# Two kinds of 128x128 transpose moved from DMA to TensorE in a fused attention and feed-forward kernel

## The chip, the cores and the metric

The kernel runs on one core of a Trainium2 chip. The metric is the device time of one execution in microseconds (us); the figure given for a kernel is the median of its runs.

## The reference: what is computed

128 blocks `x[b]` of 128 tokens by 256 features pass through two gated cross-attention layers and two gated feed-forward layers. Both attentions have 16 heads of 16 features and read the same 128 context tokens of the block; the second one has projections and a mask. Cut to what matters:

```
x = x + tanh(g_xattn[0]) * attention(layernorm(x), ctx, ctx)            # pass A
x = x + tanh(g_ffn[0])   * fp8_linear(layernorm(x))                     # pass A
x = x + tanh(g_xattn[1]) * masked_attention(layernorm(x) Wq, ctx Wk, ctx Wv) Wo   # pass B
x = x + tanh(g_ffn[1])   * ternary_linear(fake_quant(layernorm(x)))     # pass B (statistics), pass C
```

The fake quantization needs the largest value over all blocks, so the last layer is a pass of its own.

## The kernel before

**Three passes.** All of `x` stays in SBUF (tile `X`). Pass A walks over the 128 blocks, then pass B, then pass C over pairs of blocks. A and B overlap for some steps at the hand-over. Each engine has its own instruction stream, written out by hand with semaphores; the stage of each block that a step `i` works on is given by `live(off)`, true when block `i + off` exists. There is no planner: an engine runs its list in order, and a wait holds all that stands behind it on that engine.

**Attention in two score products.** Scores are computed transposed or not, twice, so that no probability matrix has to be transposed. First `max_mm` (L999) puts q·k into the PSUM tiles `bank_max`, with queries on the partitions, and VectorE's `max_of` (L793) takes the negative row maximum of 8 heads at a time into `a_nmax`. GpSimd's `top_of_shift` (L438, L440) splits that maximum into a bf16 part and a bf16 remainder and writes them to `sh`, 128 queries by 4x128 columns, of which few hold values. `sh` must then stand with queries on the free dimension: that is the transpose to `sh_T`. Two steps later `exp_mm` (L1003) computes the scores again, transposed, into `bank_exp`, and `add_shift` (L994) adds the shift with two matmuls of 32 rows of ones by `sh_T`. ScalarE's `exp_of` (L552) makes `probs`. TensorE's `weigh` (L1008) multiplies them with V into `bank_o`, ScalarE copies that out (`attn_copy`, L549), and `attn_transposes` (L987) turns it back.

**Order on TensorE in a step of pass A.** `fill_a(i, 0)`: `add_shift` of block `i-2`, then `max_mm` of block `i` and `exp_mm` of block `i-2` in turns; `attn_transposes` of block `i-3`; transposes of `xn` and `ctx` of block `i+1` (L1048, L1052); on odd steps from 9 the fp8 layer's product L1059; `fill_a(i, 1)`, the other halves; `weigh` with the first half of the probabilities; on even steps the transposes L1075; `weigh` with the second half.

**Order on TensorE in a step of pass B.** `fill_b(i, 0)`; `attn_transposes`; `project_pair` (L1134); the V projection (L1147); `fill_b(i, 1)`; `weigh`; the transposes L1163 and L1172; `weigh`; the output projection (L1191). Here the mask is added by seeding the banks: VectorE writes `mask_b` to `bank_max` (`max_seed`, L854), ScalarE writes the transposed mask `mask_T` to `bank_exp` (`exp_seed`, L601).

**The transposes of the change.** SyncE's queue issues a DMA transpose `sh` to `sh_T` for every block in both passes, and one of `mask_b` to `mask_T` for every block of pass B, each after a wait for its source:

```python
sp.wait_ge(a_shift_made, i + 1)
sp.dma_start(sh_T[k % 2].rearrange("p (b t) -> p b t", b=4), sh, transpose=True)\
  .then_inc(sh_T_in[k % 2], 16)
```

TensorE waits for it (`sh_T_landed`) ahead of `add_shift`, GpSimd ahead of the next `top_of_shift`, and ScalarE (`mask_T_landed`) ahead of the second `exp_seed` of a step. The same queue also issues the loads of `ctx`, `x` and the mask.

Of the kernel before, what the change touches and what calls it, by code (L numbers as in the profile page):

```python
# [13 lines left out]
P = 128  # L14
# [24 lines left out]
def build(nc, x, ctx, mask, g_xattn, g_ffn, f8_kernel, in_scale, kernel_scale, f8_bias,  # L39
# [12 lines left out]
    with stack:  # L52
# [133 lines left out]
        sh_T_in = [sem(f"sh_T_in{n}") for n in range(2)]  # L186
        mask_T_in = [sem(f"mask_T_in{n}") for n in range(2)]
# [12 lines left out]
        a_shift_made = sem("a_shift_made")  # L200
        a_scores = sem("a_scores")
# [38 lines left out]
        b_shift_made = sem("b_shift_made")  # L240
        b_exp_seeded = sem("b_exp_seeded")
# [71 lines left out]
        def sh_T_landed(b, again):  # L313
            return sh_T_in[b % 2], 16 * (again * NB // 2 + b // 2 + 1)

        def mask_T_landed(b):
            return mask_T_in[b % 2], 16 * (b // 2 + 1)

# [17 lines left out]
        def _(sp):  # L336
# [16 lines left out]
            def step_a(i, k, live):  # L353
                if i == 13:
                    sp.wait_ge(tern_made, 1)
                if live(3):
                    if live(-1):
                        sp.wait_ge(a_v_made, i)
                    sp.dma_start(a_ctx[(k + 3) % RING], ctx_d[:, i + 3, :]).then_inc(ctx_in[(k + 3) % RING], 16)
                if live(7):  # L360
                    sp.dma_start(xs(i + 7), x_d[:, i + 7, :]).then_inc(x_in[(k + 7) % UNROLL], 16)
                if live(0):
                    sp.wait_ge(a_in_out, i + 1)
                    sp.dma_start(out_d[:, i, :], U[k % RING][:, DC:2 * DC, :].rearrange("p c t -> p (c t)"))\
                      .then_inc(ctx_T_out[k % RING], 16)
                    sp.wait_ge(a_shift_made, i + 1)
                    sp.dma_start(sh_T[k % 2].rearrange("p (b t) -> p b t", b=4), sh, transpose=True)\
                      .then_inc(sh_T_in[k % 2], 16)

            def step_b(i, k, live):  # L370
                if live(4):
                    if i < 0:
                        sp.wait_ge(a_v_made, NB + i + 1)
                        sp.wait_ge(*ctx_T_landed(NB + i))
                    else:
                        sp.wait_ge(b_v_proj, i + 1)
# [5 lines left out]
                if live(0):  # L382
                    sp.wait_ge(b_mask_made, i + 1)
                    if live(-2):
                        sp.wait_ge(b_exp_seeded, 2 * i - 2)
                    sp.dma_start(mask_T[k % 2], mask_b[k % RING], transpose=True).then_inc(mask_T_in[k % 2], 16)
                    sp.wait_ge(b_shift_made, i + 1)
                    if live(-2):
                        sp.wait_ge(b_scores, 2 * i - 2)
                    sp.dma_start(sh_T[k % 2].rearrange("p (b t) -> p b t", b=4), sh, transpose=True)\  # L390
                      .then_inc(sh_T_in[k % 2], 16)
# [16 lines left out]
        def _(pool):  # L408
# [33 lines left out]
            def step_a(i, k, live):  # L442
# [37 lines left out]
            def step_b(i, k, live):  # L480
# [38 lines left out]
                if live(0):  # L519
                    if live(-1):  # L520
                        pool.wait_ge(*sh_T_landed(i - 1, 1))
                    else:
                        pool.wait_ge(*sh_T_landed(NB - 1, 0))
                    pool.wait_ge(b_max_made, i + 1)
                    top_of_shift(k % 2).then_inc(b_shift_made, 1)
# [11 lines left out]
        def _(act):  # L537
# [21 lines left out]
            def step_a(i, k, live):  # L559
# [45 lines left out]
            def step_b(i, k, live):  # L605
# [32 lines left out]
                if live(-1):  # L638
                    act.wait_ge(*mask_T_landed(i - 1))
                    if live(-2):  # L640
                        act.wait_ge(b_probs_made, 2 * (i - 2) + 2)
                    exp_seed((k + 1) % 2).then_inc(b_exp_seeded, 1)
# [309 lines left out]
        def _(pe):  # L952
# [30 lines left out]
            def attn_transposes(ctx_of=None):  # L983
                for g in range(G):
                    if ctx_of is not None and g >= 2:
                        pe.wait_ge(*ctx_landed(ctx_of + g - 2, 1))
# [3 lines left out]
            def add_shift(n, ring, start, masked=0):  # L990
                for r in (2 * (1 - n), 2 * (1 - n) + 1):
                    if r == 3 and masked:
                        pe.wait_ge(a_masked, masked)
# [18 lines left out]
            def fill_a(i, n, k, live):  # L1012
# [3 lines left out]
                if live(-2):  # L1016
                    if n == 1:
                        pe.wait_ge(a_probs_made, 2 * (i - 2) + 1)
                    else:
                        pe.wait_ge(*sh_T_landed(i - 2, 0))  # L1020
                    add_shift(n, k % 2, True, i + 1 if live(0) and n == 0 else 0)
# [16 lines left out]
            def step_a(i, k, live):  # L1038
# [5 lines left out]
                if live(1):  # L1044
# [9 lines left out]
                    last.then_inc(a_in_Td, 1)  # L1054
                if odd and live(-9):
# [7 lines left out]
                if live(-2):  # L1063
                    if live(-3):
                        pe.wait_ge(a_attn_normed, i - 2)
                    if not live(0):
                        pe.wait_ge(a_v_made, i - 1)
                if live(-2):
                    for c in range(DC):
                        for j in range(HG):  # L1070
                            weigh((k + 2) % RING, 1, c, j)
# [13 lines left out]
            def fill_b(i, n, k, live):  # L1085
# [16 lines left out]
                if live(-2):  # L1102
                    if n == 0:
                        pe.wait_ge(*sh_T_landed(i - 2, 1))
                    add_shift(n, k % 2, False).then_inc(b_scores, 1)

            def step_b(i, k, live):
# [8 lines left out]
                if live(-2) and not live(2):  # L1116
                    pe.wait_ge(b_shift_made, i - 1)
                fill_b(i, 0, k, live)
                if live(-3):
                    pe.wait_ge(b_attn_out, i - 2)  # L1120
                    attn_transposes(i + 1 if odd and live(1) else None).then_inc(b_attn_back, 1)
                elif odd and live(1):
                    for b in range(1, 3):
                        pe.wait_ge(*ctx_landed(i + b, 1))
# [3 lines left out]
                def project_pair(w, src):  # L1128

                    for n in range(DC):  # L1130
                        for c in range(DC):
                            if n == 1 and c == 0 and live(-1):
                                pe.wait_ge(b_shift_made, i)
# [16 lines left out]
                fill_b(i, 1, k, live)  # L1150
                if live(-2):
                    if live(-3):
                        pe.wait_ge(b_attn_normed, i - 2)
                    for c in range(DC):
                        for j in range(HG):
                            if live(4) and c == 0 and j == 2:
# [85 lines left out]
```

## Time and profile before

| | |
|---|---|
| median of 3 runs | 2017.72 us (2017.0 to 2018.26) |
| profiled execution, its own time | 2017.72 us |
| its span | 2015.9 us |
| granted TensorE clock, mean | 0.977 |
| TensorE busy | 1867.5 us (93%) |
| VectorE busy | 1805.5 us (90%) |
| ScalarE busy | 1518.5 us (75%) |
| GpSimd busy | 1348.0 us (67%) |
| DMA, share of 16 engines | 25.1% |

By the 25 us stretches, setup lasts to about 62 us, pass A to about 750 us, the hand-over to about 810 us, pass B to about 1900 us and pass C to the end. Shares over the whole span mix these passes, which have different limits; rows are to be read pass by pass. A TensorE row's duration includes the latency of the pipeline, so the distance between the starts of neighbours says what an instruction costs the engine.

### The profile page before, as it was taken

How to read it: one execution, taken by the hardware profiler on the slowest of the kernel's cores; microseconds unless marked ns; L12 is line 12 of the kernel's file. 1: busy time of each engine (PE TensorE's matmuls, PEld its weight loads, DVE VectorE, ACT ScalarE, POOL GpSimd, SP SyncE). 2: the span in 40 equal slices, each digit the busy share in tenths (PEclk: the TensorE clock that was granted, in tenths of full speed). 3: DMA queues.
4: the chain of work that ended last, by engine and by line, in shares of the span. 5: the costliest groups of instructions: out<-in, count | busy, mean ns of one | idle time of the engine just before them, and what ended most of it. 6: DMA issues, size and time to landing. Idle time of an engine off the chain costs nothing.

```text
span 2015.9 us, 56029 instructions
## 1 busy us (share of the span) xinstructions
PE 1867.5 (93%) x22560; PEld 1299.4 (64%) x22560; DVE 1805.5 (90%) x3446; ACT 1518.5 (75%) x2375; POOL 1348.0 (67%) x2676
## 2 busy tenths in 40 slices
PE   3899999899999987999999999999999999999678
PEld 2566666666666665677677777776777777776354
DVE  4799999999999997899999999999999999998489
ACT  1688888888888884777777777777777777777489
POOL 2699999999999984466666666666666666665400
PEclk7899999999999998999999999999999999999789
DMA  2333333333333321112111111111121111211045
GB/s 74 93 96 96 96 98 97 96 96 98 101 96 97 97 78 26 43 42 42 45 45 44 44 45 43 44 45 43 43 43 45 45 43 45 42 43 38 10 144 191
DMA packets 273797, 135.61 MB, mean 67 GB/s; under 512 B 173184, under 2 KB 273536, under 8 KB 273536
## 3 DMA queue, kind: packets, MB, share of 16 engines
q1 hardware_dynamic: 273536, 132.03, 25.1%
q8 instruction: 176, 2.88, 0.6%
q14 instruction: 85, 0.70, 0.1%
HBM read 60.63 MB, written 33.55 MB: 47 GB/s over the span
## 4 chain that ended last, share of the span: by engine, by line
PE 55%; DVE 5%; ACT 0%; POOL 0%; POOLq 0%; issue 0%; DVEq 0%
PE bank_max L999 13%; PE bank_t L1134 11%; PE bank_o L1008 7%; PE bank_m L1191 7%; PE bank_m L1147 5%; PE bank_o L987 4%; PE bank_exp L994 3%; PE bank_t L1163 2%; DVE X L942 2%; PE bank_t L1172 1%; DVE U L938 1%; DVE probs L945 1%; PE bank_exp L1003 1%; DVE bank_max L854 0%; DVE a_nmax L793 0%; ACT probs L552 0%
## 5 line engine op out<-in xcount | busy, mean ns | idle before, releaser
L552 ACT ACTIVATE probs<-bank_exp 128x1024 f32<-128x1024 f32 x512 | 524.3, 1024 | 340.3 <-PE bank_exp L994 245.0
L793 DVE TENSOR_REDUCE a_nmax<-bank_max 128x8 f32<-128x1024 f32 x512 | 623.9, 1219 | 60.8 <-PE bank_max L999 58.7
L1003 PE MATMUL bank_exp<-UM,U 32*128 32x256 f32 x4096 | 558.4, 390 | 3.4 <-ACT bank_exp L601 3.4
L1008 PE MATMUL bank_o<-probs,V 128*17 128x128 f32 x8192 | 325.6, 277 | 41.8 <-ACT probs L552 40.0
L1003 PEld LDWEIGHTS bank_exp<-UM,U 32*128 32x128 f32 x4096 | 360.4, 185 | 5.3 <-issue 4.8
L854 DVE CAST bank_max<-mask_b 128x1024 f32<-128x1024 bf16 x256 | 314.3, 1228 | 17.8 <-DVE a_nmax L793 0.5
L1008 PEld LDWEIGHTS bank_o<-probs,V 128*17 128x17 f32 x8192 | 180.6, 97 | 196.1 <-ACT probs L552 96.1
L999 PE MATMUL bank_max<-UM,U 32*128 32x256 f32 x2048 | 295.5, 406 | 5.5 <-DVE a_nmax L793 3.2
L999 PE MATMUL bank_max<-UM 32*128 32x256 f32 x2048 | 290.2, 400 | 7.8 <-DVE bank_max L854 7.8
L601 ACT ACTIVATE bank_exp<-sh_T 128x1024 f32<-128x1024 bf16 x256 | 262.6, 1026 | 4.3
L505 POOL TENSOR_SCALAR UM<-U,heads_eo 128x256 f32<-128x256 f32 x128 | 61.5, 481 | 270.8 <-DVE U L888 270.8
L999 PEld LDWEIGHTS bank_max<-UM 32*128 32x128 f32 x2048 | 175.1, 184 | 97.8 <-issue 48.6
L994 PE MATMUL bank_exp<-sh_T,ones_b 32*128 32x512 bf16 x1024 | 197.9, 381 | 11.0 <-DMA sh_T<-sh 3.1
L999 PEld LDWEIGHTS bank_max<-UM,U 32*128 32x128 f32 x2048 | 178.1, 187 | 14.5 <-issue 3.8
L987 PEld LDWEIGHTS bank_o<-identf,attn_T 128*128 128x128 f32 x1024 | 107.6, 141 | 96.4 <-issue 78.0
L987 PE MATMUL bank_o<-identf,attn_T 128*128 128x128 f32 x1024 | 168.0, 287 | 0.0
L549 ACT ACTIVATE attn_T<-bank_o 128x512 f32<-128x512 f32 x256 | 152.8, 597 | 19.5 <-PE bank_o L1008 19.5
L516 POOL TENSOR_TENSOR ff_y<-ff_y,gamma_bc 128x256 f32<-128x256 f32 x128 | 93.1, 727 | 107.8 <-ACT ff_y L624 107.8
L556 ACT ACTIVATE xn<-X,a_shift,a_rstd 128x256 f32<-128x256 f32 x256 | 145.1, 591 | 5.1 <-POOL a_shift L456 5.1
L1191 PE MATMUL bank_m<-wT,ff_xy 128*128 128x256 f32 x512 | 146.9, 410 | 0.5 <-ACT ff_xy L636 0.5
L438 POOL CAST sh<-a_nmax 128x16 bf16<-128x16 f32 x256 | 108.8, 425 | 51.8 <-DVE a_nmax L793 51.4
L461 POOL TENSOR_SCALAR UM<-U,heads_eo 128x512 f32<-128x512 f32 x128 | 101.8, 795 | 45.8 <-ACT U L572 45.7
(161 smaller groups left out, 4113.9 us busy)
## 6 DMA issues: line engine op xcount, KB each, us to landing
X<-in_x SPq DMA_DIRECT2D x128, 128.0 KB, 2.3
ctx<-in_ctx SPq DMA_DIRECT2D x128, 128.0 KB, 2.3
out_y<-U SPq DMA_DIRECT2D x128, 128.0 KB, 2.1
ctx<-out_y SPq DMA_DIRECT2D x128, 128.0 KB, 2.2
out_y<-X SPq DMA_DIRECT2D x64, 256.0 KB, 2.1
mask_i<-in_mask_BxSxS_ik SPq DMA_DIRECT2D x128, 64.0 KB, 1.8
sh_T<-sh SPq DMA_TRANSPOSE x256, 2.4
sh_T<-mask_b SPq DMA_TRANSPOSE x128, 2.3
```

Of the source, the lines that this page charges most:

```text
L549: return nc.scalar.activation(attn_T[:, :, :].rearrange("p g t -> p (g t)"), bank_o[:, :], ACT.Copy)
L552: return nc.scalar.activation(a_probs[n], exp_pair[:, :, :, :].rearrange("p i h t -> p (i h) t"), ACT.Exp, scale=SCALE)
L601: return nc.scalar.activation(exp_pair[:, :, :, :].rearrange("p i h t -> p (i h) t"), mask_T[ring].rearrange("p (o t) -> p o t", o=1).broa ...
L793: return v.tensor_reduce(a_nmax[:, k2, n * H // 2:(n + 1) * H // 2], max_pair[:, :, :, :].rearrange("p i h t -> p (i h) t"), axis=AX.X, op ...
L854: return v.tensor_copy(max_pair[:, :, :, :].rearrange("p i h t -> p (i h) t"), mask_b[ring].rearrange("p (o t) -> p o t", o=1).broadcast_t ...
L987: last = nc.tensor.transpose(bank_o[:, g * P:(g + 1) * P], attn_T[:, g, :], identf[:, :])
L994: last = mm(exp_pair[:, r % 2, :, :], ones_b[32 * r:32 * r + 32, :], sh_T[ring][32 * r:32 * r + 32, :], start=start, stop=False, skip_grou ...
L999: return mm(max_pair[:, r % 2, 2 * c:2 * c + 2, :], now[0][32 * r:32 * r + 32, c, :], now[1][32 * r:32 * r + 32, c, :, :], start=start, st ...
L1003: return mm(exp_pair[:, r % 2, 2 * c:2 * c + 2, :], before[0][32 * r:32 * r + 32, c, :], before[1][32 * r:32 * r + 32, c, :, :], start=Fal ...
L1008: return mm(bank_o[32 * j:32 * j + VW, (2 * c + n) * P:(2 * c + n + 1) * P], V[k4][:, 8 * c + 2 * r + e, :], a_probs[n][:, r % 2 * HG + 2 ...
L1134: last = mm(bank_t[0][:, n * D:(n + 1) * D].rearrange("p (b t) -> p b t", b=2), w[:, c, n * P:(n + 1) * P], src(c), start=c == 0, stop=c = ...
L1191: last = mm(bank_m[:, D:2 * D], cn_nT[:, c, :], woT[:, c, :], start=c == 0, stop=c == DC - 1)
```

## The change

The DMA transposes of `sh` and `mask_b` go. TensorE transposes them instead, four 128x128 bf16 pieces of `sh` in pass A, and four pieces and `mask_b` in pass B, into the PSUM tile `bank_tb[1]`, and ScalarE copies the result to SBUF (512 columns in A, 640 in B). TensorE does so one step after `sh` is made, ScalarE right behind. The waits for the DMAs go, waits for `a_shift_made`, `a_shift_Td`, `a_shift_out` and those of pass B take their place. The wait for `a_masked` in `fill_a(i, 0)` moves from between the two matmuls of `add_shift` to ahead of both. The core of the diff:

```diff
@@ SyncE, step_a and step_b
-                    sp.wait_ge(a_shift_made, i + 1)
-                    sp.dma_start(sh_T[k % 2].rearrange("p (b t) -> p b t", b=4), sh, transpose=True)\
-                      .then_inc(sh_T_in[k % 2], 16)
...
-                    sp.dma_start(mask_T[k % 2], mask_b[k % RING], transpose=True).then_inc(mask_T_in[k % 2], 16)
...
@@ GpSimd
-                    if live(-1):
-                        pool.wait_ge(*sh_T_landed(i - 1, 0))
...
@@ ScalarE, step_a, behind the copy L572
+                if live(-1):
+                    act.wait_ge(a_shift_Td, i)
+                    nc.scalar.activation(sh_T[(k + 1) % 2], bank_tb[1][:, 0:4 * P], ACT.Copy).then_inc(a_shift_out, 1)
@@ ScalarE, step_b, behind the first exp_of, ahead of the first exp_seed
+                if live(-1):
+                    act.wait_ge(b_shift_Td, i)
+                    nc.scalar.activation(sh_mask_T[(k + 1) % 2], bank_tb[1][:, 0:5 * P], ACT.Copy)\
+                      .then_inc(b_shift_out, 1)
@@ ScalarE, step_b, ahead of the second exp_seed
-                    act.wait_ge(*mask_T_landed(i - 1))
@@ TensorE, fill_a
-                    else:
-                        pe.wait_ge(*sh_T_landed(i - 2, 0))
-                    add_shift(n, k % 2, True, i + 1 if live(0) and n == 0 else 0)
+                    elif live(0):
+                        pe.wait_ge(a_masked, i + 1)
+                    add_shift(n, k % 2, True)
@@ TensorE, step_a, behind the transposes L1052, ahead of L1059
+                if live(-1):
+                    pe.wait_ge(a_shift_made, i)
+                    for b in range(4):
+                        last = nc.tensor.transpose(bank_tb[1][:, b * P:(b + 1) * P], sh[:, b * P:(b + 1) * P],
+                                                   ident[:, :])
+                    last.then_inc(a_shift_Td, 1)
@@ TensorE, step_a and step_b, in the first weigh, behind its first product
+                            if live(-1) and c == 0 and j == 1:
+                                pe.wait_ge(a_shift_out, i)
@@ TensorE, step_b, behind attn_transposes, ahead of project_pair
+                if live(-1):
+                    pe.wait_ge(b_shift_made, i)
+                    for b in range(4):
+                        if odd and live(1) and b >= 2:
+                            pe.wait_ge(*ctx_landed(i + b - 1, 1))
+                        nc.tensor.transpose(bank_tb[1][:, b * P:(b + 1) * P], sh[:, b * P:(b + 1) * P], ident[:, :])
+                    nc.tensor.transpose(bank_tb[1][:, 4 * P:5 * P], mask_b[(k + 3) % RING], ident[:, :])\
+                      .then_inc(b_shift_Td, 1)
```

## Rows read from the trace of the kernel before

**Rows 1.** Engine busy time by stretch: PE, PEld, DVE, ACT, POOL (x instructions), granted clock, DMA share, GB/s

```profile
300.00:325.00 25.00, 23.18 (x368) 16.21 (x364) 24.92 (x52) 20.98 (x32) 23.37 (x39) 1.00 0.35 92
...
825.00:850.00 25.00, 25.00 (x273) 17.69 (x272) 21.57 (x39) 17.17 (x27) 10.41 (x29) 1.00 0.20 46
...
1825.00:1850.00 25.00, 25.00 (x274) 17.48 (x273) 21.61 (x35) 18.20 (x29) 16.88 (x37) 1.00 0.17 40
```

**Rows 2.** Page, the chain that ended last: share of the span by engine

```profile
PE 55%; DVE 5%; ACT 0%; POOL 0%; POOLq 0%; issue 0%; DVEq 0%
```

**Rows 3.** Waits over the span (us, times, longest), and landing time of the transpose

```profile
PEld bank_exp L994 <- DMA sh_T<-sh: 4.9, 6, 1.4
...
sh_T<-sh SPq DMA_TRANSPOSE x256, 2.4
```

**Rows 4.** Groups in pass A, 200 to 700 us: count, busy us, mean ns

```profile
L793 DVE TENSOR_REDUCE a_nmax<-bank_max 128x8 f32<-128x1024 f32 x181 | 219.3, 1212 | 4.9 <-PE bank_max L999 3.5
...
L1059 PE MATMUL bank_m<-f_w,ff_qT 128*128 128x256 bf16 x180 | 27.0, 273 | 0.0
L1075 PE MATMUL bank_t<-ident,ff_qq 128*128 128x128 bf16 x180 | 17.9, 222 | 7.0 <-DVE ff_qq L826 7.0
...
L593 ACT ACTIVATE ff_qT<-bank_t 128x512 bf16<-128x512 bf16 x45 | 26.3, 585 | 0.0
```

**Rows 5.** TensorE's timeline in pass A, an even and an odd step: start, duration

```profile
301.13 0.38 PE L1052 MATMUL bank_t<-identf,ctx 128*128 128x128 f32 x2
301.62 0.39 PE L994 MATMUL bank_exp<-sh_T,ones_b 32*128 32x512 bf16 x2
...
306.51 0.38 PE L1052 MATMUL bank_t<-identf,ctx 128*128 128x128 f32 x2
306.73 0.60 PE L1059 MATMUL bank_m<-f_w,ff_qT 128*128 128x256 bf16 x4
307.26 0.39 PE L994 MATMUL bank_exp<-sh_T,ones_b 32*128 32x512 bf16 x2
...
308.06 0.38 PE L999 MATMUL bank_max<-UM,U 32*128 32x256 f32 x2
308.13 0.38 PE L1003 MATMUL bank_exp<-UM,U 32*128 32x256 f32 x2
```

**Rows 6.** The other engines in the same two steps

```profile
302.94 1.02 ACT L552 ACTIVATE probs<-bank_exp 128x1024 f32<-128x1024 f32 x1 [0.73 <-PE bank_exp L1003]
...
305.96 1.02 ACT L552 ACTIVATE probs<-bank_exp 128x1024 f32<-128x1024 f32 x1
...
307.48 0.68 ACT L578 ACTIVATE ff_y<-bank_m,scales 128x512 bf16<-128x512 f32 x1
308.56 1.02 ACT L552 ACTIVATE probs<-bank_exp 128x1024 f32<-128x1024 f32 x1 [0.40 <-PE bank_exp L1003]
...
308.49 1.23 DVE L793 TENSOR_REDUCE a_nmax<-bank_max 128x8 f32<-128x1024 f32 x1
...
306.26 0.27 POOL L440 TENSOR_TENSOR sh<-a_nmax,sh 128x16 bf16<-128x16 f32 x1
```

**Rows 7.** TensorE's timeline in pass B: one step, and the next start of `attn_transposes`

```profile
1302.52 0.48 PE L999 MATMUL bank_max<-UM 32*128 32x256 f32 x2
...
1307.91 0.66 PE L987 MATMUL bank_o<-identf,attn_T 128*128 128x128 f32 x4
1308.40 1.89 PE L1134 MATMUL bank_t<-ctx,wT 128*128 128x256 f32 x8
...
1311.09 0.48 PE L999 MATMUL bank_max<-UM 32*128 32x256 f32 x2
...
1316.48 0.66 PE L987 MATMUL bank_o<-identf,attn_T 128*128 128x128 f32 x4
```

**Rows 8.** ScalarE and GpSimd in the same stretch of pass B

```profile
1309.07 1.03 ACT L601 ACTIVATE bank_exp<-sh_T 128x1024 f32<-128x1024 bf16 x1
...
1316.03 0.27 POOL L440 TENSOR_TENSOR sh<-a_nmax,sh 128x16 bf16<-128x16 f32 x1
```

More of the change, by code:

```diff
@@ L185, in build @@
         ctx_T_out = [sem(f"ctx_T_out{n}") for n in range(RING)]
-        sh_T_in = [sem(f"sh_T_in{n}") for n in range(2)]
-        mask_T_in = [sem(f"mask_T_in{n}") for n in range(2)]
         a_stats = sem("a_stats")
@@ L200, in build @@
         a_shift_made = sem("a_shift_made")
+        a_shift_Td = sem("a_shift_Td")
+        a_shift_out = sem("a_shift_out")
         a_scores = sem("a_scores")
@@ L240, in build @@
         b_shift_made = sem("b_shift_made")
+        b_shift_Td = sem("b_shift_Td")
+        b_shift_out = sem("b_shift_out")
         b_exp_seeded = sem("b_exp_seeded")
@@ L311, in ctx_landed @@
             return ctx_in[b % RING], 16 * (again * NB // RING + b // RING + 1)
[L313 to L317, printed above, removed]
         def ctx_T_landed(b):
@@ L638, in step_b @@
                 if live(-1):
-                    act.wait_ge(*mask_T_landed(i - 1))
                     if live(-2):
                         act.wait_ge(b_probs_made, 2 * (i - 2) + 2)
+                    else:
+                        act.wait_ge(b_shift_out, i)
                     exp_seed((k + 1) % 2).then_inc(b_exp_seeded, 1)
@@ L981, in _, with attn_transposes, add_shift @@
             pe.wait_ge(setup_done, 1)
-            def attn_transposes(ctx_of=None):
+            def attn_transposes():
                 for g in range(G):
-                    if ctx_of is not None and g >= 2:
-                        pe.wait_ge(*ctx_landed(ctx_of + g - 2, 1))
                     last = nc.tensor.transpose(bank_o[:, g * P:(g + 1) * P], attn_T[:, g, :], identf[:, :])
                 return last
-            def add_shift(n, ring, start, masked=0):
+            def add_shift(n, ring, start):
                 for r in (2 * (1 - n), 2 * (1 - n) + 1):
-                    if r == 3 and masked:
-                        pe.wait_ge(a_masked, masked)
                     last = mm(exp_pair[:, r % 2, :, :], ones_b[32 * r:32 * r + 32, :],
@@ L1067, in step_a @@
                         pe.wait_ge(a_v_made, i - 1)
+                if live(-1) and not live(-2):
+                    pe.wait_ge(a_shift_out, i)
                 if live(-2):
@@ L1070, in step_a @@
                         for j in range(HG):
+                            if live(-1) and c == 0 and j == 1:
+                                pe.wait_ge(a_shift_out, i)
                             weigh((k + 2) % RING, 1, c, j)
@@ L1115, in step_b @@
                     pe.wait_ge(b_masked, i + 1)
-                if live(-2) and not live(2):
-                    pe.wait_ge(b_shift_made, i - 1)
                 fill_b(i, 0, k, live)
@@ L1120, in step_b @@
                     pe.wait_ge(b_attn_out, i - 2)
-                    attn_transposes(i + 1 if odd and live(1) else None).then_inc(b_attn_back, 1)
+                    attn_transposes().then_inc(b_attn_back, 1)
+                if live(-1):
[6 more added lines that the diff above has]
+                      .then_inc(b_shift_Td, 1)
                 elif odd and live(1):
-                    for b in range(1, 3):
-                        pe.wait_ge(*ctx_landed(i + b, 1))
+                    for b in range(2, 4):
+                        pe.wait_ge(*ctx_landed(i + b - 1, 1))
                 if live(3):
@@ L1131, in project_pair @@
                         for c in range(DC):
-                            if n == 1 and c == 0 and live(-1):
-                                pe.wait_ge(b_shift_made, i)
                             last = mm(bank_t[0][:, n * D:(n + 1) * D].rearrange("p (b t) -> p b t", b=2),
@@ L1150, in step_b @@
                 fill_b(i, 1, k, live)
+                if live(-1) and not live(-2):
+                    pe.wait_ge(b_shift_out, i)
                 if live(-2):
@@ L1155, in step_b @@
                         for j in range(HG):
+                            if live(-1) and c == 0 and j == 1:
+                                pe.wait_ge(b_shift_out, i)
                             if live(4) and c == 0 and j == 2:
```

15 lines of the change are left out of this document (removed).

## The prediction

> **What bounds the kernel now.** I read the stretches of 25 us first, because the passes have different limits. In pass A VectorE is busy for 24.92 of 25 us, TensorE for 23.18 and GpSimd for 23.37; in pass B TensorE is busy for all of the 25 us in each of the 41 stretches from 825 to 1850 us, and no other engine comes near [rows 1]. The chain that ended last says the same over the whole span: TensorE holds over half of it [rows 2]. A busy TensorE is not proof of one without gaps, so I read its timeline next. In pass B a step takes 1311.09 - 1302.52 = 8.57 us, and where the new work will stand, L1134 starts 0.49 us after the first of four transposes L987, about 0.12 us for each [rows 7]: nothing waits there. Pass B is bound by TensorE's issue.
>
> Pass A needs more care. 181 maxima in 500 us, four to a pair of steps, make 11.05 us for a pair [rows 4]. Three engines pass the work round without slack. The second fill of the odd step starts at 307.26; it puts out its last `max_mm` at 308.06 + 0.38 = 308.44, and VectorE starts the maximum at 308.49; its last `exp_mm` is out at 308.51, and ScalarE starts the exponential at 308.56, having been idle for 0.40 us [rows 5, 6]. So 0.05 us behind TensorE both go on: in the odd step the fill is on the path. And what holds that fill is TensorE's own list: the exponential that it must wait for ended at 305.96 + 1.02 = 306.98, 0.28 us before it starts, while L1059 was issued up to 306.73 + 4 x 0.109 = 307.17 (45 groups of four in 27.0 us are 0.600 a group, less one duration of 0.273, over three) and the last 0.09 us go to the turn from full-array to 32-row work [rows 4 to 6]. In the even step the transposes L1052 are issued by 301.13 + 0.22 = 301.35, and the fill starts at 301.62: some 0.17 us of that gap is a real wait [rows 5].
>
> **What is removed.** The DMA transposes take 2.4 us to land, but two steps lie between their source and their use, and TensorE's weight loads were held by them six times in the whole span, for 4.9 us together, 1.4 us at the longest [rows 3]. I take 3 us as gained, since part of such a stall is caught up, between 0 and 5. SyncE's queue loses its waits for `sh`; the loads behind them are never what TensorE waits for in the rows above, so that is worth nothing.
>
> **What is added on TensorE.** Transposes of 128x128 bf16 exist before: L1075 runs in groups of four, 45 groups in 17.9 us or 0.398 us a group, of which 0.222 is one instruction's own duration, so a further one costs (0.398 - 0.222) / 3 = 0.059 us [rows 4]. The bound from below is half of the 256-column L1059, 0.054 us; from above it is the fp32 transpose L987 at 0.12 us [rows 4, 7]. I take 0.059 because it is the same instruction.
>
> Pass B: five of them stand between L987 and L1134, in a stream that has no gap there, 0.295 us a step. 41 stretches of 25 us at 8.57 us are 120 steps [rows 1, 7]; in the other 8 at the two ends the engines wait for one another, but the way still leads through TensorE mostly. I count all 128: 128 x 0.295 = 37.8 us. Bounds: 120 x 5 x 0.054 = 32 and 128 x 5 x 0.12 = 77 us.
>
> Pass A: four cost 0.236 us. In the odd step, in front of L1059, nothing hides them: 0.24 us. In the even step 0.17 us is hidden, 0.07 us is not, of which part is lost in VectorE's own queue; I take 0.04. Odd steps with L1059 are 9 to 127, so 60 pairs: 60 x 0.28 = 16.8 us. If VectorE alone set the pace it would be 0; if both steps paid in full, 64 x 0.47 = 30 us.
>
> **What is added on ScalarE.** A copy of 512 bf16 columns out of PSUM takes 0.585 us [rows 4], and about 0.5 us of the queue, as neighbours overlap by 0.1. In the even step of pass A it falls into 0.73 us of idle time ahead of L552. In the odd step there are 0.40 us of idle time, and the fill that L552 waits for comes 0.24 us later, together 0.64 us: hidden by 0.1 us [rows 6]. Without this cover every tenth costs 6 us over 60 pairs. In pass B 640 columns take about 0.7 us, from 0.585 x 640 / 512; that moves `exp_seed` from 1309.07 to about 1309.7, ending at 1310.7, while the fill that needs it starts at 1311.09 and will come 0.3 us later: hidden [rows 7, 8]. At the very end, where the queues are empty, one such copy stands on the chain: 0.6 us.
>
> **The new waits.** In pass A TensorE waits for `a_shift_made` with L1059 and the fill behind it. GpSimd finished `sh` at 306.53, TensorE comes to it at about 306.73: 0.2 us to spare on the odd step [rows 5, 6]. In pass B GpSimd ends at 1316.30 and TensorE arrives after L987, at about 1316.92: 0.6 us [rows 7, 8]. The wait for ScalarE's copy inside `weigh` stands behind the fill: in the odd step the copy would end at 307.48 + 0.59 = 308.07, and the fill at 308.51 or later; in the even step the copy must end by 302.94, and TensorE has to sit until that exponential ends at 303.96 in any case [rows 5, 6]. The wait for `a_masked` comes earlier by one of the two products of L994, 0.39 us at the very most, and no wait for GpSimd's masks shows on TensorE in steady steps. All these at nothing.
>
> The Trainium skill (TensorE: Matmul & The Clock Gate, Part 4: PE-mode transpose) gives about 275 ns for such a transpose inside a kernel. That is near the 222 ns that L1075 shows as the duration of one, but four of them took 0.398 us here, not 1.1 [rows 4], so I do not multiply it. By the page's figure taken as a cost for each, pass B would be 5 x 0.275 x 128 = 176 us slower, an estimate that the spacing contradicts.
>
> **Sum.** The durations come from one profiled execution, of span 2015.9 us and own time 2017.72 us, which is also the median of the runs. 37.8 + 16.8 + 0.6 - 3 = 52 us, so 2017.7 + 52 = 2070 us, 2.6% slower.
>
> **Rivals.**
> - Pass A gives nothing away, because VectorE, busy for 24.92 of 25 us, sets the pace by itself and TensorE's 1.8 us of idle time in 25 (0.8 us a pair) takes the 0.47 us. For it: the busy share. Against it: VectorE's start 0.05 us behind TensorE's last product. 37.8 + 0.6 - 3 = 35 us: 2053 us.
> - The new path through ScalarE costs more than its room in pass A: the copy is late, L578 behind it is late, and the exponential of 308.56 starts after ScalarE instead of TensorE; or GpSimd's `sh` comes after TensorE. For it: room of only 0.1 and 0.2 us. Against: both ties are to the same steps and move with them. A quarter of a microsecond more in each pair is 60 x 0.25 = 15 us: 2085 us.
> - bf16 transposes between fp32 work cost what the fp32 ones do, 0.12 us. Against: L1059, bf16, follows fp32 at once. In pass A a pair would pay 0.48 and 0.48 - 0.17 = 0.31 us: 77 + 60 x 0.79 - 3 = 121 us: 2139 us.
> - Faster: the DMAs disturbed more than their waits show, and TensorE has room in pass B after all. It would have to hide all 0.295 us of a step and the cost in pass A, and give back the 5 us of DMA waits: about 2013 us. It decides from the point where TensorE's true gap between L987 and L1134 reaches the whole 0.295 us; four transposes at the 0.11 us that two L1052 show, 0.22 us up to L1059, leave 0.05 [rows 5, 7]. The Trainium skill (VectorE: DVE Perf Modes, The three transpose paths) speaks for this side: 390 ns on TensorE against 1309 ns by DMA, and it advises TensorE where PSUM may be the destination. That compares latencies; the 2.4 us here lie behind two steps of other work.
> - The change does nothing, since the transposes were hidden and stay hidden: 2018 us. It needs the same gap.
>
> **Numbers.** Forecast as summed 0.55; pass A free 0.18; ScalarE or GpSimd late 0.15; dear transposes 0.07; no change 0.02; faster 0.03. The range takes in the first three cases and the spread of their bounds: 2045 to 2095 us. The kernel's runs lie within 0.06% of one another, and 0.2% (4 us) is about what can be told from no change: faster 0.03, same 0.02, slower 0.95.
>
> **What would show it.** A step of pass B of 8.86 us, with L1134 0.78 us behind L987. A pair of steps of pass A of about 11.3 us, with VectorE idle by about 0.2 us ahead of the odd step's second maximum, waiting for TensorE. ScalarE in pass A at over 90%. No wait for `sh` or for ScalarE's copy of any size on TensorE. It would be wrong if the distance L987 to L1134 stayed near 0.5 us, if transposes were spaced at 0.1 us or more, or if a wait for POOL L440 or the new copies appeared on TensorE in pass A.

## The result, and the profile after

The changed kernel takes 2068.69 us (median of 4 runs, 2063.22 to 2070.93), the kernel before 2017.36 us (median of 4, 2016.51 to 2018.26). The ratio is 1.0252 with a 95% interval of 1.024 to 1.0266: slower by 51.3 us. The profiled execution has a span of 2068.9 us and an own time of 2070.72 us, each 53.0 us above that of before.

The first view is the chain that ended last and the DMA packets, on the page of the changed kernel's profile.

```profile
PE 55%; DVE 5%; ACT 0%; POOL 0%; POOLq 0%; issue 0%; DVEq 0%
...
DMA packets 114056, 97.91 MB, mean 47 GB/s; under 512 B 13440, under 2 KB 113792, under 8 KB 113792
```

TensorE still holds 55% of the chain, as in [rows 2]. 159,741 of 273,797 DMA packets are gone and the DMA engines' share fell from 25.1% to 14.9%, which bought almost no time.

The same stretches as in [rows 1] in the changed kernel (busy us of PE, PEld, DVE, ACT, POOL, granted clock, DMA share, GB/s):

```profile
300.00:325.00 25.00, 22.90 (x383) 16.45 (x371) 23.37 (x50) 23.03 (x36) 23.16 (x40) 1.00 0.22 66
825.00:850.00 25.00, 25.00 (x273) 18.12 (x267) 20.99 (x35) 18.96 (x30) 11.48 (x28) 1.00 0.07 21
```

In pass B TensorE is busy for all of the 25 us, before and after. In pass A VectorE falls from 24.92 to 23.37 us of 25 and ScalarE rises from 20.98 to 23.03. The clock is full in all of them.

TensorE's timeline over one step of pass B, to be laid beside [rows 7] (start, duration, engine, line, count):

```profile
1304.34 0.48 PE L980 MATMUL bank_max<-UM 32*128 32x256 f32 x2
...
1309.73 0.66 PE L970 MATMUL bank_o<-identf,attn_T 128*128 128x128 f32 x4
1310.22 0.39 PE L1114 MATMUL bank_t<-ident,sh 128*128 128x128 bf16 x4
1310.45 0.22 PE L1115 MATMUL bank_t<-ident,mask_b 128*128 128x128 bf16 x1
1310.50 1.95 PE L1127 MATMUL bank_t<-xn_T,wT 128*128 128x256 f32 x8
1312.29 1.03 PE L1140 MATMUL bank_m<-wT,ctx 128*128 128x256 f32 x4
1313.24 0.48 PE L980 MATMUL bank_max<-UM 32*128 32x256 f32 x2
```

The step is 1313.24 - 1304.34 = 8.90 us instead of 8.57. From the first `attn_T` transpose to the fp32 product behind the new work are 1310.50 - 1309.73 = 0.77 us instead of 0.49: 0.28 us for five transposes. A further 0.05 us lies inside that product: from L1127 to L1140 it takes 1.79 us here, and it took 1.73 before, from 1308.40 in [rows 7] to this row of TensorE's timeline of the kernel before:

```profile
1310.13 1.03 PE L1147 MATMUL bank_m<-wT,ctx 128*128 128x256 f32 x4
```

TensorE's timeline in an odd step of pass A, to be laid beside [rows 5]:

```profile
308.66 0.38 PE L1033 MATMUL bank_t<-identf,ctx 128*128 128x128 f32 x2
308.88 0.39 PE L1039 MATMUL bank_t<-ident,sh 128*128 128x128 bf16 x4
309.11 0.60 PE L1046 MATMUL bank_m<-f_w,ff_qT 128*128 128x256 bf16 x4
309.64 0.39 PE L975 MATMUL bank_exp<-sh_T,ones_b 32*128 32x512 bf16 x2
...
310.51 0.38 PE L984 MATMUL bank_exp<-UM,U 32*128 32x256 f32 x2
```

ScalarE in the same step; beside it stands [rows 6]:

```profile
309.63 0.59 ACT L553 ACTIVATE sh_T<-bank_t 128x512 bf16<-128x512 bf16 x1
310.11 0.69 ACT L558 ACTIVATE ff_y<-bank_m,scales 128x512 bf16<-128x512 f32 x1
310.94 1.02 ACT L529 ACTIVATE probs<-bank_exp 128x1024 f32<-128x1024 f32 x1
```

In this step the transposes put 0.23 us (309.11 - 308.88) between the fp32 transposes and the bf16 product. ScalarE's queue is done at 310.11 + 0.69 = 310.80, TensorE's last `exp_mm` at 310.89, and the exponential starts at 310.94: still behind TensorE, as before, with the new copy inside what was idle time.

VectorE's groups and waits in pass A, 200 to 700 us (us in all, mean ns, idle time ahead; then total, times, longest wait):

```profile
L778 DVE TENSOR_REDUCE a_nmax<-bank_max 128x8 f32<-128x1024 f32 x180 | 217.8, 1210 | 18.3 <-PE bank_max L980 18.3
...
DVE a_nmax L778 <- PE bank_max L980: 18.3, 79, 0.3
...
DVE st6f L825 <- POOL X L450: 6.2, 10, 0.6
```

The maximum waits for TensorE 79 times, 18.3 us together or 0.23 us each time, where it did for 3.5 us before [rows 4].

Which of the two steps of a pair pays is read from the starts of `attn_transposes`, once in each step. TensorE's timeline of the kernel before, an even step and then an odd one:

```profile
300.42 0.66 PE L987 MATMUL bank_o<-identf,attn_T 128*128 128x128 f32 x4
...
305.80 0.66 PE L987 MATMUL bank_o<-identf,attn_T 128*128 128x128 f32 x4
...
311.38 0.66 PE L987 MATMUL bank_o<-identf,attn_T 128*128 128x128 f32 x4
```

The same in the changed kernel:

```profile
302.57 0.66 PE L970 MATMUL bank_o<-identf,attn_T 128*128 128x128 f32 x4
...
307.95 0.66 PE L970 MATMUL bank_o<-identf,attn_T 128*128 128x128 f32 x4
...
313.76 0.66 PE L970 MATMUL bank_o<-identf,attn_T 128*128 128x128 f32 x4
```

The even step takes 5.38 us in both kernels. The odd step takes 5.58 us before and 5.81 after. The medians over some 50 steps of each kind say the same: 5.38 and 5.59 us before, 5.38 and 5.81 after. The odd step pays for its four transposes in full, 0.22 us, and the even step pays nothing.

I divided the profiled executions at two marks, the start times of VectorE's last (256th) maximum of pass A and of its last `max_seed`:

```
                                         before     after    more
start of pass A's last maximum            749.6     758.4    +8.7
from there to the last max_seed          1124.7    1166.2   +41.5
from there to the end of the span         141.6     144.4    +2.8
```

The last part differs in TensorE's granted clock where pass B runs out, from 10 to 30 us behind the second mark. This is the stretch in the kernel before and then in the changed one, with the columns of [rows 1]:

```profile
1884.30:1904.30 20.00, 16.20 (x120) 9.80 (x120) 3.68 (x12) 9.42 (x15) 7.02 (x16) 0.73 0.00 1
```

```profile
1934.50:1954.50 20.00, 17.30 (x114) 9.96 (x114) 2.71 (x10) 9.33 (x14) 5.66 (x11) 0.57 0.00 1
```

### The profile page after: what moved, and what is told of

It reads as the page before. It is cut to its first block, busy times and chain, and to the rows that moved or that the text cites. A ratio compares the mean times of both kernels' runs of the same rounds, so it can differ in the third digit from the quotient of the medians.

```text
span 2068.9 us, 57567 instructions
## 1 busy us (share of the span) xinstructions
PE 1932.8 (93%) x23712; PEld 1374.7 (66%) x23712; DVE 1789.8 (87%) x3446; ACT 1640.9 (79%) x2631; POOL 1347.8 (65%) x2676
## 3 DMA queue, kind: packets, MB, share of 16 engines
q1 hardware_dynamic: 113792, 94.23, 14.9%
## 4 chain that ended last, share of the span: by engine, by line
PE 55%; DVE 5%; ACT 0%; POOL 0%; POOLq 0%; issue 0%; DVEq 0%
PE bank_max L980 13%; PE bank_t L1127 11%; PE bank_o L989 7%; PE bank_m L1188 7%; PE bank_m L1140 5%; PE bank_o L970 3%; PE bank_exp L975 3%; PE bank_t L1160 2%; DVE X L927 2%; PE bank_t L1114 1%; PE bank_t L1169 1%; DVE U L923 1%; PE bank_exp L984 1%; DVE probs L930 1%; PE bank_t L1115 0%; DVE bank_max L839 0%
## 5 line engine op out<-in xcount | busy, mean ns | idle before, releaser
L984 PEld LDWEIGHTS bank_exp<-UM,U 32*128 32x128 f32 x4096 | 365.4, 185 | 5.3 <-issue 4.2
L444 POOL TENSOR_SCALAR UM<-U,heads_eo 128x512 f32<-128x512 f32 x128 | 106.6, 833 | 55.1 <-ACT U L549 55.0
L1140 PE MATMUL bank_m<-wT,ctx 128*128 128x256 f32 x512 | 131.4, 379 | 0.0
```

The costliest lines, as they stand in the source:

```text
L984: return mm(exp_pair[:, r % 2, 2 * c:2 * c + 2, :], before[0][32 * r:32 * r + 32, c, :], before[1][32 * r:32 * r + 32, c, :, :], start=Fal ...
L1140: last = mm(bank_m[:, 0:D], ctx_T[(k + 1) % RING][:, c, :], wvT[:, c, :], start=c == 0, stop=c == DC - 1)
```

## The experiments

The experiments ran on three chips, where the kernel before had medians of 2022.5, 2023.8 and 2022.7 us instead of 2017.4. So every run is given as its ratio to runs of the kernel before on the same chip, with a 95% interval. "Pair" is the mean time of two steps of pass A, over 55 pairs without its ends, from the start times of VectorE's maxima: 11.04 us before and 11.19 after; "step" is that of pass B, 8.57 and 8.90. The kernel before was profiled only where it took 2017.4 us. Where it was slower by 5 or 6 us its pair may have been longer than 11.04 us by about 0.1, so small differences from 11.04 say little.

**The change in pass A alone.** Pass B is put back to the form of before, with its DMA transposes.

> The change in pass A alone; pass B goes on with its DMA transposes. My theory (TensorE's issue in both passes): pass A as in the changed kernel, 11.19 us for a pair of steps against 10.97 of before (median), pass B at 8.57 us a step as before, about 2027 us in all, 9 us above the kernel before. Rival (the cost of pass B comes in with something that pass A or the hand-over brings, or half of the whole loss is in pass A): 2043 us or more. Rival (VectorE paces pass A by itself): 2017 us or a little less, since the DMA waits go.

Measured: 1.0035 (1.0023 to 1.0047), pair 11.19, step 8.57. Pass A costs 0.35%, 7 us (5 to 9.5 by the interval). It isn't free, but it is half of the 13.8 us that I gave it with the DMA waits taken off (16.8 - 3); most of the loss is pass B's.

**TensorE's part alone**, in the kernel before, with the DMA transposes kept and nothing of it read:

```diff
                     last.then_inc(a_in_Td, 1)
+                for b in range(4 if live(-1) else 0):
+                    nc.tensor.transpose(bank_tb[1][:, b * P:(b + 1) * P], ident[:, :], ident[:, :])
...
+                for b in range(5 if live(-1) else 0):
+                    nc.tensor.transpose(bank_tb[1][:, b % 4 * P:(b % 4 + 1) * P], ident[:, :], ident[:, :])
```

> The kernel before with its DMA transposes, plus four transposes of the identity on TensorE in each step of pass A and five in each step of pass B, at the places of the change, with no wait, no copy and no reader. My theory: TensorE's issue is the whole cost, so a step of pass B takes 8.90 us and a pair of steps of pass A 11.19 us in the undisturbed median; the DMA waits of before stay, 3 to 5 us: 2070 to 2074 us. Rival (ScalarE's copy or the new waits are a part of the cost): below 2060 us, the more the more they cost.

Measured: 1.0234 (1.0216 to 1.0252), pair 11.22, step 8.90. Without a copy, without a new wait, the step of pass B is that of the changed kernel to 0.01 us, and the median pair is 11.19 us in both.

**ScalarE's part alone**, in the kernel before. The copies read a constant in SBUF, where those of the change read PSUM, and take 622 ns in pass A and 695 ns in pass B:

```diff
+                if live(-1):
+                    if i > 1:
+                        act.wait_ge(idle_out, i - 1)
+                    nc.scalar.activation(idle_T[:, 0:4 * P].rearrange("p (o t) -> p o t", o=4),
+                                         ident[:, :].rearrange("p (o t) -> p o t", o=1)
+                                         .broadcast_to([P, 4, P]), ACT.Copy).then_inc(idle_out, 1)
                 if odd and live(-9):
...
                     exp_of(1).then_inc(b_probs_made, 1)
+                if live(-1):
+                    act.wait_ge(idle_out, NB + i - 1)
+                    nc.scalar.activation(idle_T.rearrange("p (o t) -> p o t", o=5),
+                                         ident[:, 0:120].rearrange("p (o t) -> p o t", o=1)
+                                         .broadcast_to([P, 5, 120]), ACT.Copy).then_inc(idle_out, 1)
```

> The kernel before with its DMA transposes, plus ScalarE's copies alone at the places of the change, 512 columns in a step of pass A and 600 in a step of pass B, from the identity in SBUF to a tile that nobody reads. My theory: hidden in ScalarE's idle time in both passes, 2017 to 2021 us, the 0.6 us at the end of pass B included; the room in the odd step of pass A is only 0.40 us here, as TensorE's fill is not late, so up to 0.1 us for each of 60 pairs, 6 us, may show: 2024 us at most. Rival (the copy is on the path in pass A): 60 x 0.25 us, 2032 us or more.

Measured: 1.0003 (0.9993 to 1.0014), step 8.57. The copies cost nothing that can be told as a whole. The waits of its pass A differ from those of the profile before, though:

```profile
DVE st6f L853 <- POOL X L469: 15.5, 25, 0.6
```

In the kernel before, VectorE waited for GpSimd's `X` once in this window, here 25 times. The pair is 11.12 us in the mean and 11.17 in the median in this profile, and the time did not move beside a kernel before of 2022.47 us. The copies need not be the reason: the same median of 11.17 us stands in the two other variants of the kernel before that follow, which have no such copies (the moved product, and the kernel without DMA transposes). So it is likely that the kernel before has this pattern too where it takes 2022 us or more. That is not shown, as no profile of it was taken there.

**Twice the transposes**, in the changed kernel; in pass B the five of the change stand behind five more:

```diff
-                    for b in range(4):
+                    for b in (0, 1, 2, 3, 0, 1, 2, 3):
...
+                    for b in (0, 1, 2, 3, 0):
+                        nc.tensor.transpose(bank_tb[1][:, b * P:(b + 1) * P], sh[:, b * P:(b + 1) * P], ident[:, :])
```

> The changed kernel with the four transposes of sh made twice in each step of pass A, and four more in front in pass B (there the first piece once and all four once, plus one extra: five more). My theory: each further one costs 0.059 us in a stream without gaps: pass B 8.90 + 0.30 = 9.20 us a step, 126 steps, 37 us; in pass A both the odd and the even step pay in full, 2 x 0.236 = 0.47 us for a pair, 60 pairs, 28 us: 2069 + 65 = 2134 us. Rival (the price of the change in pass B is a turn between kinds of work and not the transposes): 2100 us or less. Rival (VectorE paces pass A): pass A adds under 10 us, 2115 us.

Measured: 1.0536 (1.0517 to 1.0554), pair 11.63, step 9.18. TensorE's timeline of one step of its pass B:

```profile
1309.15 0.66 PE L970 MATMUL bank_o<-identf,attn_T 128*128 128x128 f32 x4
1309.65 0.44 PE L1112 MATMUL bank_t<-ident,sh 128*128 128x128 bf16 x5
1309.93 0.39 PE L1116 MATMUL bank_t<-ident,sh 128*128 128x128 bf16 x4
1310.15 0.22 PE L1117 MATMUL bank_t<-ident,mask_b 128*128 128x128 bf16 x1
1310.21 1.95 PE L1129 MATMUL bank_t<-ctx,wT 128*128 128x256 f32 x8
```

The second five lengthen the step by 0.28 us, 0.056 us each, while the first five cost 0.33: so a step pays 5 x 0.056 and 0.05 us once, which agrees with the longer L1127 above (1.95 us for its eight products here too). In pass A the second four cost a pair 11.63 - 11.19 = 0.44 us, which is 8 x 0.056: there both steps pay in full. The first four cost 0.22 us, which is one step's share: the even step still had room for them.

**What holds the odd fill of pass A.** I had named TensorE's own list, with L1059 ahead of the fill. In the kernel before, that product is moved behind the odd step's second fill and the first `weigh` that follows it, and ScalarE's copy that reads it goes to the next step. This is TensorE's part of the edit:

```diff
-                if odd and live(-9):
+                if odd and live(-9) and i >= A_ALONE:
                     pe.wait_ge(a_fq_out, (i - 9) // 2 + 1)
...
+                if odd and live(-9) and i < A_ALONE:
+                    pe.wait_ge(a_fq_out, (i - 9) // 2 + 1)
+                    for b in range(2):
+                        for c in range(DC):
+                            last = mm(bank_m[:, b * D:(b + 1) * D], ff_qT2[:, DC * b + c, :], f8_w[:, c, :],
+                                      start=c == 0, stop=c == DC - 1)
+                    last.then_inc(a_fy_made, 1)
```

> The kernel before with the fp8 layer's product (L1059) moved on TensorE from ahead of the odd step's second fill to behind the first weigh, where TensorE waits for ScalarE's second exponential by about 0.57 us, and with ScalarE's copy of its result (L578) moved to the next even step, behind the copy of U. Only in the steps of pass A alone; all is computed. My theory (TensorE's own list holds the odd step's second fill): the fill starts about 0.2 us earlier, and a pair of steps of pass A falls from 10.97 to about 10.8 us, as VectorE has some 0.2 us of slack a pair: 8 to 12 us off the kernel before. Rival (VectorE and its sharing with GpSimd pace pass A): no change within 3 us. Rival (the product is late in its new place and holds the next weigh): slower by up to 10 us.

Measured: 0.9998 (0.999 to 1.0007), pair 11.13, step 8.57. No gain. TensorE's timeline in an odd step of it:

```profile
306.99 0.38 PE L1058 MATMUL bank_t<-identf,ctx 128*128 128x128 f32 x2
307.52 0.39 PE L1000 MATMUL bank_exp<-sh_T,ones_b 32*128 32x512 bf16 x2
307.80 0.48 PE L1005 MATMUL bank_max<-UM,U 32*128 32x256 f32 x2
...
309.44 0.61 PE L1082 MATMUL bank_m<-f_w,ff_qT 128*128 128x256 bf16 x4
```

VectorE's maximum in the same step:

```profile
306.55 1.19 DVE L799 TENSOR_REDUCE a_nmax<-bank_max 128x8 f32<-128x1024 f32 x1
```

ScalarE's exponential in the same step:

```profile
306.44 1.03 ACT L552 ACTIVATE probs<-bank_exp 128x1024 f32<-128x1024 f32 x1
```

The fill now starts at 307.52, 0.05 us behind the exponential that it needs (306.44 + 1.03 = 307.47), but its first `max_mm` has to wait for VectorE, which ends at 306.55 + 1.19 = 307.74, and starts at 307.80. The profile of the kernel before already has that tie. These are VectorE's maximum ahead of the odd step's second fill, and that fill's first `max_mm`:

```profile
306.07 1.19 DVE L793 TENSOR_REDUCE a_nmax<-bank_max 128x8 f32<-128x1024 f32 x1
```

```profile
307.31 0.48 PE L999 MATMUL bank_max<-UM,U 32*128 32x256 f32 x2
```

VectorE ended at 306.07 + 1.19 = 307.26, the moment at which the fill started [rows 5], and the first `max_mm` came 0.05 us behind both. TensorE's list and VectorE's queue were tied; taking one away frees nothing.

**The same move in the changed kernel.**

> The changed kernel with the same move of the fp8 layer's product and of ScalarE's copy. My theory: with the product gone, the four transposes of sh fit into the odd step's wait for the exponential as they nearly do in the even step; a pair of steps of pass A falls from 11.19 us to 10.9 to 11.0, 11 to 15 us off the changed kernel, which leaves it about 36 to 42 us (pass B) above the kernel before: 1.018 to 1.021. ScalarE's even step then holds three copies ahead of the exponential, about 0.2 us more than its room, which may eat half of the gain. Rival (VectorE with GpSimd paces pass A): 1.025 as the changed kernel.

Measured: 1.0188 (1.0174 to 1.0202), pair 11.10, step 8.90. Here the ratio is 0.6% lower than the changed kernel's 2.5%, some 12 us. The profile accounts for about half of that: a pair of 11.10 instead of 11.19 us, 5.5 us over 60 pairs. In the odd step the transposes had made TensorE's list the only thing that held the fill, and without the product that step takes 5.61 us in the median instead of 5.81. But VectorE then holds its first `max_mm` again. This is VectorE's maximum, then TensorE's first `max_mm` in an odd step of this run:

```profile
505.80 1.19 DVE L784 TENSOR_REDUCE a_nmax<-bank_max 128x8 f32<-128x1024 f32 x1
```

```profile
507.04 0.48 PE L986 MATMUL bank_max<-UM,U 32*128 32x256 f32 x2
```

The maximum ends at 505.80 + 1.19 = 506.99, 0.05 us ahead of 507.04. The even step has grown from 5.38 to 5.57 us in the median, since ScalarE now has three copies ahead of its exponential and begins it right behind the third:

```profile
502.09 0.69 ACT L564 ACTIVATE ff_y<-bank_m,scales 128x512 bf16<-128x512 f32 x1
502.66 1.04 ACT L529 ACTIVATE probs<-bank_exp 128x1024 f32<-128x1024 f32 x1
```

The two ratios come from different chips, and a few us of the 12 may be due to that.

**The order in pass B.** The block of new transposes stands ahead of `attn_transposes`, right behind the fill:

```diff
-                if live(-3):
-                    pe.wait_ge(b_attn_out, i - 2)
-                    attn_transposes().then_inc(b_attn_back, 1)
                 if live(-1):
...
+                if live(-3):
+                    pe.wait_ge(b_attn_out, i - 2)
+                    attn_transposes().then_inc(b_attn_back, 1)
                 if live(3):
```

> The changed kernel with the five transposes of pass B ahead of the four fp32 attn_transposes instead of behind them, right after the bf16 product of sh_T. It asks where the 0.33 us a step come from, when five times 0.059 is 0.295. If the 0.035 us are a turn from bf16 to fp32 work on the full array that the place of the change adds, the step stays at 8.90 us, since the turn only moves, or falls to 8.86 if the turn behind the product of sh_T covers it. If the five transposes themselves cost 0.066 each, it stays at 8.90 too. If the wait for sh comes too early now, the step is longer, above 9.0 us, 2080 us or more in all. Total 2064 to 2070 us otherwise.

Measured: 1.0169 (1.0155 to 1.0183), pair 11.19, step 8.81. TensorE's timeline of one step of it:

```profile
1300.45 0.48 PE L980 MATMUL bank_max<-UM 32*128 32x256 f32 x2
...
1305.54 0.38 PE L975 MATMUL bank_exp<-sh_T,ones_b 32*128 32x512 bf16 x2
1305.85 0.40 PE L1111 MATMUL bank_t<-ident,sh 128*128 128x128 bf16 x4
1306.08 0.22 PE L1112 MATMUL bank_t<-ident,mask_b 128*128 128x128 bf16 x1
1306.14 0.61 PE L970 MATMUL bank_o<-identf,attn_T 128*128 128x128 f32 x4
1306.58 1.89 PE L1127 MATMUL bank_t<-xn_T,wT 128*128 128x256 f32 x8
...
1309.27 0.48 PE L980 MATMUL bank_max<-UM 32*128 32x256 f32 x2
```

The same instructions in another order take 0.09 us less a step: the 0.05 us at L1127 is gone (1.89 us for the eight, as before the change), and the four fp32 transposes take 0.44 us instead of 0.49. That order matters is shown. Why is not: a weight load takes 97 ns in bf16 and 141 in fp32 in the groups of weight loads, and the difference of 0.044 us would fit the second part if the first load behind the 32-row work is what TensorE waits for.

**Without the DMA transposes**, in the kernel before: `sh_T` and `mask_T` are set to zero once, and GpSimd's waits for the transposes become waits for its own last shift. The kernel leaves out the shift and pass B's mask, so its output is not the reference's.

> The kernel before without any transpose of sh and mask_b: the DMA transposes and the waits for them are left out, sh_T and mask_T are zeros from the start, so the shift and pass B's mask are missing from the exponent. Everything else runs. It gives what the DMA transposes cost the kernel before. My theory: about 3 us, at most 5, all in pass A's disturbed steps, 0.9975 to 0.999 of the kernel before; pass B stays at 8.57 us a step. Rival (the DMAs disturb more than their waits show): more than 8 us less, below 0.996, and a shorter step of pass B.

Measured: 0.9987 (0.9978 to 0.9996), pair 11.09, step 8.57. All 256 transposes of `sh` and the 128 of the mask together had cost 0.13%, 2.6 us (1 to 4.5 by the interval).

**The changed kernel again, beside both moves at once.** The first is unchanged; the second has both the order of pass B and the moved product of pass A.

> The changed kernel unchanged, beside the kernel before on the chip of the experiments, where the kernel before takes 2022 to 2024 us instead of 2017. The other experiments are to be held against it. Theory: the parts add up: pass A alone gave 1.0035, and 0.33 us a step in 126 steps of pass B are 42 us, so 1.0243 (2072 us); if parts of pass A's loss were already in the slower runs of the kernel before here, 1.022 to 1.0235.

Measured: 1.0249 (1.0229 to 1.0269), pair 11.19, step 8.90: the loss is the same on another chip.

> The changed kernel with both moves, the fp8 product out of the odd step's way in pass A and the five transposes of pass B ahead of attn_transposes. Theory: the two savings are in different passes and add up: pass B 8.81 us a step, 11 us off, pass A as with the first move alone, 5 to 10 us off: 2050 to 2055 us, 1.013 to 1.016 of the kernel before. So a transpose on TensorE stays dearer than the hidden DMA, since five transposes still need 0.24 us of a stream without gaps. Rival (the two savings are the same one, or a run's drift): 2058 us or more.

Measured: 1.0136 (1.0115 to 1.0156), pair 10.99, step 8.81. Beside the changed kernel on the same chip this is 23.7 us less, of which 0.09 us in 126 steps of pass B are 11 and 0.20 us in 60 pairs of pass A are 12. Pass A is now no slower than before the change (11.04), and what is left, 1.36% or 28 us, is about pass B's 0.24 us a step (128 x 0.24 = 31 us). It takes off nearly half of the loss; none of the versions with transposes on TensorE reaches the kernel before.

## Why the prediction came out as it did

The forecast was 52 us and the runs give 51.3. The sum is closer than its terms, which missed in both directions: pass B and the end cost 3.7 and 2.2 us more than their terms, and pass A with the DMA waits 5.1 us less. That these nearly cancel is luck; that TensorE's issue in pass B makes up most of the loss is not.

- **What bounds pass B**: TensorE's issue, as forecast. Shown: transposes on TensorE alone, in the kernel before, give the step of the changed kernel, 8.90 us.
- **The price of a transpose**: 0.059 forecast, 0.056 by doubling. But the step grew by 0.33 and not by 0.295 us: I left out the 0.05 us that the fp32 products behind the transposes (L1127) take longer. The term was 37.8 us and measured 41.5.
- **The price by latency**: 222 ns is still the duration of one alone (L1115), and four at L1114 take 0.39. Multiplying a latency by a count, as the estimate of 176 us did, is refuted by the step.
- **Pass A, mechanism**: as put, the odd step comes late behind TensorE. The odd step's growth from 5.59 to 5.81 us, the same growth with transposes on TensorE alone, and the odd step's fall to 5.61 us when the product moves away in the changed kernel show it.
- **Pass A, size**: 0.22 us in the median pair (10.97 to 11.19), not 0.28. The odd step pays 0.22 us, four times 0.056. The even step pays nothing, where I took 0.04: its fill starts only 0.05 us later behind `attn_transposes` in the median (1.25 instead of 1.20 us), and its first `max_mm` stands at 1.28 us in both kernels, 0.05 us behind the end of VectorE's maximum. The step lost nothing because VectorE was due then.
- **Pass A, the long pairs**: the net over pass A is 8.7 us, where my terms made 16.8 - 3 = 13.8. Before, 46 of 55 pairs took 10.97 us and the others 11.1 to 12.2; after, none takes more than 11.3. So the mean pair grew by only 11.19 - 11.04 = 0.15 us, and 60 x 0.15 = 9 us. Of the twelve profiles only the four that keep the DMA transposes in pass A have pairs of over 11.3 us among shorter ones (4, 4, 1 and 5 of 55); the kernel before without them has none above 11.24 us. So the longest pairs belong to the DMA transposes.
- **Pass A, the reason I gave for the fill's start**: wrong as a sole reason. I wrote that TensorE's own list holds it. With the list shortened in the kernel before, nothing was won, since VectorE's maximum was due at the same moment (307.26). My reading of the rows left out that end of VectorE's, which the timeline has. The tie did not make the delay cheaper: the odd step lost all of the transposes' time. The rival "pass A is free", which rests on VectorE's 24.92 of 25 us, is refuted by 1.0035 for pass A alone, yet VectorE does hide the even step's transposes.
- **ScalarE's copies and the new waits at nothing**: borne out. The copies alone gave 1.0003, and transposes without copies or waits gave the changed kernel's median pair and step. No wait of TensorE for the copy of `sh` and the mask is in the trace. ScalarE in pass A is busy for 23.03 of 25 us, 92%.
- **DMA waits gone**: 3 us forecast, 2.6 measured by leaving the transposes out. Two steps lay between a transfer of 2.4 us and its use, so its latency was never the price.
- **The end**: 0.6 us forecast, 2.8 us more in the profile. The term left out the clock. From 10 to 30 us behind the last `max_seed` the granted clock is 0.57 in the changed kernel, with 144.4 us left at that mark, and 0.73 before, with 141.6 us. The changed kernel profiled again and the one with the product moved have 0.57 with 144.5 and 144.4 us; the other kernels have 0.67 to 0.74 and 141.8 to 142.5 us, or 0.79 and 0.90 with under 140 us. With the transposes ahead of `attn_transposes` it is 0.74 and 142.5 us, so the copy and the rest cost 0.9 us. That the clock makes the other 2 us is read from this agreement of twelve profiles; no run set the clock by itself.

## What to carry to other kernels

Work that is moved off a DMA queue to an engine is priced by the receiving engine's slack in that stage, not by how slow the DMA was: 2.4 us of hidden latency was exchanged for 0.33 us a step of a queue without gaps, and with pass A's share that lost 2.5%. Price short instructions by the slope of a group (one more of them), not by the duration of one, and look at the instruction behind them too. Before naming one engine as what holds a wait, check when the others would have been ready: where two are tied, removing one gives nothing, and here a delay of TensorE still cost its full length.

## What the runs showed of the hardware

**The order of bf16 and fp32 work on TensorE.** The same 17 instructions a step (five bf16 transposes, four fp32 ones, eight fp32 products) take 0.09 us less when the bf16 ones come first behind 32-row work: 8.81 instead of 8.90 us a step, 11 us over the pass.

**VectorE beside GpSimd.** The same operation of the kernel before, L833, took 0.98 us beside GpSimd's sum over 256 columns (L467, 309.60 to 310.33), and 0.42 us when GpSimd was idle or at a cast of 16 columns:

```profile
309.63 0.98 DVE L833 TENSOR_SCALAR spare<-spare 128x512 uint32<-128x512 uint32 x1
...
750.77 0.42 DVE L833 TENSOR_SCALAR spare<-spare 128x512 uint32<-128x512 uint32 x1
```

The Trainium skill (SBUF — State Buffer, SBUF: two separate sides) says that GpSimd and certain VectorE operations (in a two-port fast mode, or with two inputs in SBUF) share a pair of ports which whoever starts first holds for its whole instruction. The trace fits that, 0.98 against 0.42 us, though no row shows the mode of L833. In several profiles of pass A the pairs fall into one of two patterns, of 10.97 and 11.17 us in the kernel before without DMA transposes. Some pairs of the changed kernel have VectorE waiting for GpSimd's `X`:

```profile
307.31 0.43 DVE L825 BATCH_NORM_STATS2 st6f<-X 128x6 f32<-128x256 f32 x1 [0.62 <-POOL X L450]
```

That these waits and the two patterns come from the shared port is argued from durations, and no run took the port away.

**The clock.** With four transposes more in a step of pass A and five more in one of pass B the granted clock stayed at 1.00 in the steady stretches, its full level of 2.4 GHz. Where pass B runs out it moves between that and 1.2 GHz, and a mean of 0.57 instead of 0.73 over 20 us went with some 2 us more in all.
